# Placing the first head's scores, maximum, exponential and inverse inside the last K and V work

### Which function is being tuned?

```python
def _L0_xattn_ref(hidden_states, cross_attention_states, attention_mask, ...):
    q = (hidden_states @ q_proj_w.T)...            # 32 heads of 128
    k = (cross_attention_states @ k_proj_w.T)...   # 8 heads of 128
    v = (cross_attention_states @ v_proj_w.T)...
    q = rmsnorm(q, q_norm_w)
    k = rmsnorm(jnp.repeat(k, n_rep, axis=1), k_norm_w)
    scores = einsum('bhqd,bhkd->bhqk', q, k) * scale + attention_mask
    attn = softmax(scores, axis=-1)
    out = einsum('bhqk,bhkd->bhqd', attn, repeat(v))
    return out @ o_proj_w.T

x = x + _L0_xattn_ref(_layernorm(x), ctx_4096, mask, ...)
x = x + _L0_ffn_ref(_layernorm(x), weight, bias, centroids, assignments)
```

### What was edited?

On TensorE, the scores of item 0 now stand behind the third Q projection, ahead of the turn of K (T-2, 1). The scores of item 1 stand at the head of the first group, ahead of the V projection. On VectorE, the maximum of item 0 stands between the Q sum of squares and the K low part (T-2, 1), and its inverse behind the last K sum. On ScalarE, the exponential of item 0 stands between the Q square and the K copy (T-2, 1), ahead of the four weight scalings and the last K square. GpSimd's and the DMA queue's lists are unchanged. The lists that moved stand behind the definitions of the group functions, which changes nothing in the order of what else they hold.

```diff
 # TensorE
+            pe.wait_ge(ctx_lo, T)
+            k_proj(T - 1, 0)
+            first_q_proj(2)
+            pe.wait_ge(q_landed[0], q_landings(0, 0))
+            scores(0, 0, 0, 0)
+            k_turn(T - 2, 1)
+            k_proj(T - 1, 1)
+            k_turn(T - 1, 0)
             group(0, 0, first_group=True)
...
-                        scores(i, g, tt, h)
+                        if not (first_group and tt == 0 and h < 2):
+                            scores(i, g, tt, h)
                         if first_group and (tt, h) == (0, 0):
+                            scores(1, g, 0, 1)
                             v_proj(T - 2, 0)
...
 # ScalarE
-                        exponentials(i, h)
+                        if not (first_group and (tt, h) == (0, 0)):
+                            exponentials(i, h)
...
+            k_square(T - 1, 0)
+            first_q_part(1)
+            first_q_square(2)
+            exponentials(0, 0)
+            k_part(T - 2, 1)
+            for k in range(C):
+                act.wait_ge(wq_loaded[k], 32)
+                w_scale(WQ_STAGE, k, wq_scaled)
+            k_square(T - 1, 1)
+            k_part(T - 1, 0)
+            act.wait_ge(k_ss, NK)
             group(0, 0, first_group=True)
...
 # VectorE, mask_max
+                if isinstance(i, int) and i == 0:
+                    dve.wait_ge(q_ss, 3)
...
-                        mask_max(i, tt, h)
+                        if not (first_group and (tt, h) == (0, 0)):
+                            mask_max(i, tt, h)
...
-                        inverse(i, h)
+                        if not (first_group and (tt, h) == (0, 0)):
+                            inverse(i, h)
...
+            k_sum(T - 1, 0)
+            first_q_low(1)
+            k_norm(T - 1, 0)
+            first_q_sum(2)
+            mask_max(0, 0, 0)
+            k_low(T - 2, 1)
+            first_q_norm(2)
+            k_sum(T - 1, 1)
+            inverse(0, 0)
             group(0, first_group=True)
```

More of the change, by code:

```diff
@@ L433, in _ @@
             k_turn(T - 2, 0)
[L435 to L440, removed]
             def q_proj(v, tt, q, parity, chunks):
@@ L754, in _ @@
             k_part(T - 2, 0)
[L755 to L764, removed]
             def q_square(v, bank, side):
@@ L1073, in _ @@
             k_norm(T - 2, 1)
[L1074 to L1080, removed]
             def q_sum(v, side):
```

### What does the profiler show before the change?

The page is one execution under the profiler, slowest core; times in us unless marked ns, Lnnn a source line. Parts: engine busy times, 40 slices in busy tenths (PEclk is TensorE's granted clock), DMA queues, the critical chain, the costliest instruction groups (busy, mean ns, idle before and its releaser), DMA issues.

```text
span 461.7 us, 8385 instructions
## 1 busy us (share of the span) xinstructions
PE 444.1 (96%) x2121; PEld 206.7 (45%) x2121; DVE 397.4 (86%) x842; ACT 290.0 (63%) x698; POOL 249.3 (54%) x318
## 2 busy tenths in 40 slices
PE   7999999999889999999999999999999999997994
PEld 4445454544334444444444444444444444443451
DVE  3988975588989999999999999998999999988686
ACT  4535643387667776777777767777777767774310
POOL 0545532448656666666666665666666665654200
PEclk9999999999989999999999999999999999999998
DMA  8981240129898999999998888888887988676402
GB/s 246 386 278 25 46 114 2 23 47 189 187 150 180 165 188 168 189 150 209 181 182 166 179 175 179 179 178 182 183 173 166 180 176 131 130 135 113 91 2 91
DMA packets 188057, 70.58 MB, mean 153 GB/s; under 512 B 175040, under 2 KB 175168, under 8 KB 187904
## 3 DMA queue, kind: packets, MB, share of 16 engines
q1 hardware_dynamic: 188032, 70.28, 73.3%
HBM read 26.22 MB, written 1.05 MB: 59 GB/s over the span
## 4 chain that ended last, share of the span: by engine, by line
PE 83%; DVE 6%; issue 4%; POOL 3%; ACT 2%; DMA 1%; SPq 0%; DVEq 0%; POOLq 0%
PE o_proj L494 18%; PE pv L477 16%; PE scores L461 15%; PE scores L349 8%; PE q_turn L449 7%; PE q_proj L449 7%; PE pv L349 3%; PE o_proj L349 3%; PE scores L582 2%; PE q_proj L349 2%; POOL stage L1365 1%; DMA stage<-in_wk 1%; PE scores L355 1%; DVE stage L1112 1%; POOL rms L1321 1%
## 5 line engine op out<-in xcount | busy, mean ns | idle before, releaser
L1365 POOL TENSOR_SCALAR stage<-ring,inv_total 128x512 f16<-128x512 f32 x128 | 97.0, 758 | 117.2 <-DVE inv_total L1097 116.9
L781 ACT ACTIVATE ring<-ring,neg_max 128x512 f32<-128x512 f32 x128 | 92.4, 722 | 77.5 <-DVE neg_max L1106 77.5
L1112 DVE SCALAR_TENSOR_TENSOR stage<-ring,inv_wide,stage 128x512 f16<-128x512 f32 x128 | 126.5, 989 | 2.8 <-POOL stage L1365 2.7
L461 PE MATMUL scores<-kT,qT 128*128 (+1 forms) x384 | 103.6, 379 | 2.1 <-DMA qT<-stage 2.1
L1106 DVE CUSTOM_DVE_ANT_0 ring<-scores,mask 128x512 f32<-128x512 f32 x128 | 87.4, 682 | 18.7 <-PE scores L461 18.6
L477 PE MATMUL pv<-ctx_mem,vals 128*128 128x512 f16 x384 | 94.7, 384 | 1.7 <-DVE stage L886 1.6
L494 PE MATMUL o_proj<-w_parts,stage 128*128 128x512 f16 x384 | 92.4, 379 | 2.9 <-DVE stage L886 1.9
L1306 POOL TENSOR_TENSOR w_parts<-stage,w_parts 128x512 f16<-128x512 f32 x68 | 79.2, 1166 | 5.0
L477 PEld LDWEIGHTS pv<-ctx_mem,vals 128*128 (+1 forms) x384 | 37.8, 99 | 48.4 <-issue 4.6
L494 PEld LDWEIGHTS o_proj<-w_parts,stage 128*128 128x128 f16 x384 | 37.2, 98 | 49.1 <-DVE stage L886 2.9
L461 PEld LDWEIGHTS scores<-kT,qT 128*128 128x128 f16 x384 | 37.5, 98 | 47.4 <-DMA qT<-stage 2.6
(11 more groups left out here) (117 smaller groups left out, 500.1 us busy)
## 6 DMA issues: line engine op xcount, KB each, us to landing
stage<-in_wq SPq DMA_DIRECT2D x36, 256.0 KB, 3.7
stage<-in_wo SPq DMA_DIRECT2D x32, 256.0 KB, 3.7
stage<-in_wk SPq DMA_DIRECT2D x8, 256.0 KB, 6.5
ctx_mem<-stage SPq DMA_TRANSPOSE x128, 3.2
stage<-in_ctx SPq DMA_DIRECT2D x4, 256.0 KB, 6.3
stage<-in_wv SPq DMA_DIRECT2D x4, 256.0 KB, 5.8
ring<-in_wv SPq DMA_DIRECT2D x4, 256.0 KB, 7.9
acc<-in_x SPq DMA_DIRECT2D x1, 1024.0 KB, 10.4
```

The source lines that it names most:

```text
L461: last = nc.tensor.matmul(S[h][:], qT[:, tt, a, h * P:(h + 1) * P], kT[:, s, b * TB:(b + 1) * TB, ds(g, 1), :].rearrange("p t o k -> p t ( ...
L781: nc.scalar.activation(ring[:, h], ring[:, h], ACT.Exp, bias=neg_max[:, h:h + 1], scale=-1.0, accum_out=total[:, h:h + 1]).then_inc(exp_re ...
L1112: nc.vector.scalar_tensor_tensor(probs[:, h, LO], ring[:, h], inv_wide[:, h:h + 1], probs[:, h, HI], ALU.mult, ALU.subtract).then_inc(p_lo, 1)
L1365: nc.gpsimd.tensor_scalar(probs[:, h, HI], ring[:, h], inv_total[:, h:h + 1], P_SCALE, ALU.mult, ALU.mult).then_inc(p_hi, 1)
```

### What were the times without the change?

| what | value |
|---|---|
| time, median of 3 runs | 462.53 us (462.26 to 463.68) |
| time of the profiled execution | 463.53 us |
| its span in the profile | 461.7 us |
| TensorE matmul (PE) busy | 444.1 us, 96% |
| VectorE (DVE) busy | 397.4 us, 86% |
| ScalarE (ACT) busy | 290.0 us, 63% |
| GpSimd (POOL) busy | 249.3 us, 54% |
| chain that ended last, over the whole span | PE 83%, DVE 6%, issue 4%, POOL 3%, ACT 2%, DMA 1% |

### Did it help?

The edit cost 0.53% of the run time.

The changed kernel takes 465.67 us (median of 6 runs, 464.56 to 466.69), the kernel before 462.54 us beside it (6 runs, 462.17 to 465.33). The ratio is 1.0053, with a 95% interval of 1.0036 to 1.0070: slower by 2.5 us, 1.7 to 3.2; the plain difference of the two medians, 3.1 us, lies inside that. The profiled execution took 465.73 us, with a span of 463.9 us. Busy time over the span hardly moved (TensorE 444.0 us, VectorE 397.6, ScalarE 289.9, GpSimd 249.3), so the loss is waiting.

What follows compares the result with a forecast made beforehand. Bound: waits over VectorE, GpSimd and ScalarE until PV at 129.50, not TensorE. Square 3.2 us later, second maximum at about 103.0, less 0.6, leaves about 2.6; end about 2.4 later: 464.9 us, range 463.3 to 466.1.

Steps and rivals of the forecast that it cites:

- The delay: On ScalarE the exponential, waiting for the maximum, holds up the last K square and VectorE's list; end about 2.4 us later.
- The square: Last K square on ScalarE, behind exponential, K copy and four scalings: start moves from 94.97 to 98.2, 3.2 us later.
- the forecast's sum of durations: ScalarE's path: 93.62 plus 0.8 maximum, 0.9 exponential, 0.68 K copy, 2.18 scalings gives 98.2 for the last K square.
- The second head's maximum: On VectorE behind the last K norm and two low parts: from 99.97 to about 103.0.
- A further 0.6 us: Taken back on VectorE for one inverse less and a first probability low part meeting less GpSimd work; about 2.6 left.
- VectorE's dense list: VectorE's list behind the second head's maximum keeps most of the 2.6 us; the end comes about 2.4 us later.
- The 0.65 us of early scores on TensorE: Score work on TensorE, counted as 0.65 us moved ahead, with nothing removed.
- The strongest way to no loss: Early inverse lets GpSimd and VectorE run ahead, VectorE's waits before 129.5 close: 462.4 us; within 0.3% had chance 0.17.

### Why the prediction came out as it did

**The cause.** The changed kernel is slower by 2.5 us (ratio 1.0053, 1.0036 to 1.0070) because on ScalarE the first head's exponential waits 2.06 us for the maximum and then runs for 0.72 us, ahead of the K copy (T-2, 1), the four weight scalings and the last K square. That holds up the square by 2.88 us and, through VectorE's list, the first PV (the product of probabilities and V) by 2.79 us. Both are counted from the start of the K norm (T-1, 0) on VectorE, which stands ahead of the moved work. The cause was shown both ways. With the exponential alone put behind that square, all else as changed, the time could not be told from before (ratio 1.0013, 0.9994 to 1.0031). With one wait added on ScalarE in the kernel before and nothing moved, the K copy waited 2.67 us, the square started 2.79 us later, and the kernel was slower by almost as much as the changed one (1.0048, 1.0029 to 1.0068).

**Forecast slower, 464.9 us, for the reason that acted.** Measured were 465.67 us. The delay was to run from the Q sum over maximum, exponential, K copy, scalings, last K square, its sum and the inverse root to the last K norm. The trace of the changed kernel shows each link in that order. That the total came so close owes something to sizes that were off on both sides, as follows.

**Its terms.** The square was forecast 3.2 us later and came 2.88 later; the forecast's sum of durations took each row to its full end, while ScalarE starts the next instruction about 0.1 us earlier (the K copy at 94.63 for 0.67 us, the scalings at 95.20). The second head's maximum was forecast about 3.0 us later (at 103.0 against 99.97) and came 3.36 us later, counted from the K norm (T-1, 0): 11.00 against 7.64. The reason is the Q low part ahead of it, which took 1.28 us instead of 0.68, as it now ran beside a GpSimd weight subtraction; the forecast had no term for that. A further 0.6 us was to be given back, by an inverse less on VectorE and by a first low part of the probabilities that meets less GpSimd work. It was, but behind that maximum: the second head's inverse came 2.78 us later (104.70 - 91.76 against 102.49 - 92.33). The low part is most of it, with 0.74 us against 1.15 before. The inverse saved nothing ahead of the maximum, which started 1.41 us behind the start of the Q low part against 0.82 before: 0.59 us more, as much as the Q low part had grown. So one meeting with GpSimd went and another came.

**Where a size was off.** The prediction let VectorE's dense list behind keep only most of 2.6 us and ended at 2.4. It kept everything: the second head's inverse is 2.78 us later and the first PV 2.79. VectorE was busy 10.46 of 12 us from 106 to 118 and 11.3 from 118 to 130 in both traces, and its waits from 104 to 130 added up to the same in both, 2.3 us for GpSimd and 0.2 for ScalarE: none of them closed up. The 0.65 us of early scores on TensorE were priced as moved work, not as a delay. In the changed kernel ScalarE's longer wait hides that delay. With the exponential put behind the last K square it shows: ScalarE waits 0.49 us for the turn of K behind the scores, the square starts 0.61 us later than before and the first PV 0.54.

**Why nothing came back for it.** Before the change, the first maximum (96.30 to 96.98 us) and the exponential lay in a time when VectorE was waiting for the last K norm's inverse root anyway, and it still waited 0.90 us behind them. Taking them out only lengthened that wait.

**The strongest way to no loss** was that the early inverse lets GpSimd and VectorE run ahead and VectorE's short waits close up. They did not. GpSimd did the first high part at 100.15 us, right behind the last inverse root (99.04, 1.01 us), as its list holds it behind that root; and VectorE's waits ahead of the last K norm grew from 1.72 to 4.11 us.

### What carries over to other kernels?

An item put earlier in an in-order list brings its own wait along, and everything behind it in that list pays. Before moving one, take the time at which its input is ready, and look at what stands behind it on the same engine: here 2.9 us of copies and scalings, which had been hidden while a projection ran, fell into the chain. Of the places tried for the exponential, the one with the least harm was behind the last K square, the instruction that VectorE waits for. That brought the loss down to what the times can't tell from none, but no gain either, since the moved work had been hidden before.

### What did the runs show of the hardware?

The stretch at the first PV cost two amounts, though the lists from there on are the same. Windows of before, then of the execution with the exponential behind the last K square (busy us of PE, PEld, DVE, ACT, POOL; clock, DMA share, GB/s):

```profile
130.00:136.00 6.00, 6.00 (x23) 2.39 (x22) 4.45 (x12) 3.04 (x9) 2.86 (x4) 0.75 1.00 152
```

```profile
130.00:136.00 6.00, 6.00 (x29) 2.71 (x28) 4.95 (x14) 4.16 (x11) 3.88 (x5) 1.00 0.97 147
```

In the profiled execution with the exponential behind the square, TensorE's granted clock was 1.00 from 130 to 136 us, and the nine PV products took 2.10 us; in that of before it was 0.75 and they took 3.79 (3.77 at 0.72 in the changed kernel). The clock fell where TensorE had been idle ahead, but the lengths of these waits don't tell the two outcomes apart. In the trace of before they were of 2.13 and 1.59 us around one set of scores; in the execution that kept the full clock they were of 2.39 and 1.34 us. With the exponential between the scalings and the square they were of 2.51 and 1.22 us, and the clock fell (0.72). From the chain of waits of the execution with the full clock:

```profile
128.57 0.61 DVE stage L890
129.18 0.14 issue
129.32 2.10 PE pv L470 x9
```

From 130.0 to 132.5 us the granted clock was 0.50 in the trace of before and 1.00 in this one: two levels. The Trainium skill, "TensorE: Matmul & The Clock Gate", Part 1, names them as 1.2 and 2.4 GHz. The 1.7 us between 3.79 and 2.10 are of the size of the loss that is studied here. They may be a part of the scatter of single times (461.84 us for that execution, 463.43 in the median of its kernel). The granted clock of each execution, a mean over its span, points that way: of 25 executions of the kernel before, the 8 at 0.994 or more took 462.33 us in the median and the 9 at 0.989 or less took 463.94, 1.6 us more. But that mean doesn't say where in the span the clock fell, and no kernel was profiled at both levels, so the share of this stretch stays open.

The same split bears on the kernel with the exponential behind the last K square. Its 6 executions at 0.994 or more took 463.28 us in the median and its 4 at 0.989 or less took 464.23, which is 0.95 and 0.29 us above the kernel before. These executions are few, but they fit the 0.54 us by which its first PV is late. This dependence on the clock is why the starts ahead of the stretch were compared, and not only the times.

GpSimd's work held up VectorE. First the trace of before, with the Q low part (99.15), GpSimd's weight subtraction (100.86) and the first low part of the probabilities (101.42):

```profile
99.15 0.68 DVE L886 SCALAR_TENSOR_TENSOR stage<-ring,stage 128x512 f16<-128x512 f32 x1
...
100.86 1.16 POOL L1306 TENSOR_TENSOR w_parts<-stage,w_parts 128x512 f16<-128x512 f32 x1
...
101.42 1.15 DVE L1112 SCALAR_TENSOR_TENSOR stage<-ring,inv_wide,stage 128x512 f16<-128x512 f32 x1
```

Then that of the changed kernel, with a K low part (100.69), the subtraction, the Q low part (101.35) and the first low part of the probabilities (104.04):

```profile
100.69 0.74 DVE L890 SCALAR_TENSOR_TENSOR kT<-scores,qk_w,kT 128x512 f16<-128x512 f32 x1
...
100.92 1.16 POOL L1315 TENSOR_TENSOR w_parts<-stage,w_parts 128x512 f16<-128x512 f32 x1
...
101.35 1.28 DVE L890 SCALAR_TENSOR_TENSOR stage<-ring,stage 128x512 f16<-128x512 f32 x1
...
104.04 0.74 DVE L1110 SCALAR_TENSOR_TENSOR stage<-ring,inv_wide,stage 128x512 f16<-128x512 f32 x1
```

The Q low part took 1.28 us beside the subtraction and 0.68 with GpSimd idle; it ended 0.55 us behind GpSimd's end. The low part of the probabilities took 1.15 us beside it, also ending 0.55 us behind GpSimd's end, and 0.74 without. The Trainium skill, "SBUF — State Buffer", section "SBUF: two separate sides", says that a VectorE instruction with two SBUF inputs and a GpSimd instruction that reads SBUF contend for a port pair, which one of them locks for its whole length while the other blocks. The trace agrees: the 0.55 us left behind GpSimd's end are most of the 0.68 us that the Q low part takes with GpSimd idle, so little was done beside it. The K low part at 100.69, which reads one of its two tensors from PSUM (the scores' buffer), overlapped the subtraction for 0.51 us and took 0.74 us, as one with GpSimd idle did before (98.50).
